# Two f32 scratch tiles of an attention block become bf16 (attention and mixture of experts on eight cores)

## The chip, the cores and the metric

The kernel runs on the 8 cores of one Trainium2 chip. Every core has the engines TensorE (PE; PEld is its weight load), VectorE (DVE), ScalarE (ACT), GpSimd (POOL) and SyncE (SP), each with an instruction stream of its own that it works through in order. The metric is the device time in microseconds of the slowest core; smaller is better.

## The reference

A layer on x of (2, 8192, 1024), 16384 tokens, cut to what matters:

```python
xn = layernorm(x)
# attention inside each token: 16 heads, 64 channels; scores are a 64 x 64 outer product
Q = (xn @ Wq + bq).reshape(b, s, 16, 64) / 8
K = (xn @ Wk + bk).reshape(b, s, 16, 64)
V = (xn @ Wv + bv).reshape(b, s, 16, 64)
scores = where(upper triangle, -inf, Q[..., :, None] * K[..., None, :])
attn = (softmax(scores) * V[..., None, :]).sum(-1)
s = attn.reshape(b, s, 1024) @ Wo + bo
# experts: the first choice sees xn, the second sees xn + 0.5 * (first result)
p = softmax(xn @ gate_W + gate_b);  (v1, v2), (e1, e2) = top_k(p, 2)
eo1 = (relu(xn @ W1[e] + b1[e]) @ W2[e] + b2[e])  selected by e1
eo2 = the same on xn + 0.5 * eo1,                 selected by e2
out = x + s * silu(layernorm(xn + v1 * eo1 + v2 * eo2) * gamma + beta)
```

The attention is no matrix product: for each token and head a 64 x 64 lower triangle of products of two numbers is formed, put through an exponential, summed along its rows, and summed again with weights V.

## The kernel before

Each core takes 2048 tokens, in two halves (`mp`) of 1024, which are 8 tiles of 128 tokens (tokens on partitions) and 2 blocks of 512. A half goes through: layernorm and gate per tile (`emit_p0_tile`), a barrier, a first sweep over the 8 experts and 2 blocks (`emit_moe_unit`, 16 units), the tiles' input for the second choice (`emit_p3_tile`), a second sweep of 16 units, a barrier, and the epilogue (output projection, second layernorm, gating, store). Every expert is computed for all tokens and selected by a mask column.

A unit is: 16 groups of 8 matmuls for the hidden layer (each group followed by a ReLU on ScalarE into `hstg`), then 128 matmuls with W2, whose 8 PSUM banks DVE adds into `acc`. W1 comes in four quarters through two slots of `w1s`, W2 of an expert (`w2res`) in two halves. Both are loaded by DMAs in POOL's queue: the quarters 2 and 3 in the middle of the unit, the quarters 0 and 1 of the next unit at its end, behind them, when the expert changes, W2 first (`prefetch`).

The attention is worked off in between: `drain(k)` issues the next k iterations (one head of one tile each, and after 16 heads a transposition of the result). A unit of the first sweep calls drain(1) after the first 8 hidden groups, then issues the W1 quarters 2 and 3, drain(1), the other 8 groups, drain(2) before the W2 matmuls, the DVE additions, the prefetch, drain(2). The second sweep has 1, 1, 1 and 0. Each half has 128 iterations; what the first sweep leaves is issued between the sweeps and beside the P3 tiles, and the rest in the second sweep.

An iteration (`emit_attn_iter`, L442) cuts the triangle into the four diagonal 16 x 16 blocks together ("B", 1024 elements a partition) and three rectangles below the diagonal (256, 512 and 768 elements). For each of the four:

- `smult`: POOL multiplies q by k (bf16, both broadcast) into `sS`
- `expb`: ScalarE puts the exponential of sS into `sE`
- `maskb` (B only): DVE multiplies sE by the bf16 tile `cmask`, in place
- `denom`: DVE reduces sE along its rows
- `vmult`: POOL multiplies sE by v (bf16) into `sW` (bf16)
- `numer`: DVE reduces sW along its rows

Four small DVE operations join the parts, and the quotient goes into `sA`. The order in which the parts are issued is written out (L537 on): score multiplies B and 1, exponential B, mask, denominator B, score multiply 2, value multiply B, and so on. sS, sE and sW have three slots each, taken in turn. Waits are set by a tracker from what each operation reads and writes. In the profile an operation bears the line of the helper that records it: L32 is a product or sum of two tiles (`TT`), L36 the scalar-and-tile form, L39 a tile with a scalar, L46 an activation, L50 a reduction, L62 a matmul, L148 a DMA.

After the second sweep sS serves again: the epilogue keeps the gamma and beta rows, replicated over the partitions, in it (`grep`, `brep`).

Of the kernel before, what the change touches and what calls it, by code (L numbers as in the profile page):

```python
# [9 lines left out]
F32 = mybir.dt.float32  # L10
BF16 = mybir.dt.bfloat16
# [153 lines left out]
def build_program(TOK, dbg=False):  # L165
# [40 lines left out]
    sb = lambda n, s, d=F32: es.enter_context(nc.sbuf_tensor(n, list(s), d))  # L206
# [22 lines left out]
    qt = sb("qt", (128, 2, D), BF16)  # L229
    kt = sb("kt", (128, 2, D), BF16)  # L230
    vt = sb("vt", (128, 2, D), BF16)
    sS = sb("sS", (128, 3, 1024), F32)
    sE = sb("sE", (128, 3, 1024), F32)
    sA = sb("sA", (128, D), F32)
    atstg = sb("atstg", (128, D), BF16)
    w1s = sb("w1s", (128, 2, 4, 1024), BF16)
# [721 lines left out]
```

How the kernel before makes its waits and increments, by code:

```python
    def _wait(self, we, src):  # L86
        kind, name, cnt = src
        if kind == "d":
            cnt = self.dma_cnt[name]
        key = (we, kind, name)
        if self.hwm.get(key, -1) >= cnt:
            return
        self.hwm[key] = cnt
        sem = self.sem[name] if kind == "e" else self.dma_sem[name]
        self.stream[we].append(lambda eng, sem=sem, cnt=cnt: eng.wait_ge(sem, cnt))
# [35 lines left out]
        def run(eng, emits=tuple(emits), sem=sem):  # L131
            n = len(emits)
            for i, em in enumerate(emits):
                inst = em(eng)
                if i == n - 1:
                    inst.then_inc(sem, 1)
# [10 lines left out]
        def run(eng, out=out, in_=in_, sem=sem):  # L147
            eng.dma_start(out, in_).then_inc(sem, 16)
# [16 lines left out]
def build_program(TOK, dbg=False):  # L165
# [694 lines left out]
        tr.barrier()  # L860
        if PH < 6:
            continue
        emit_epilogue_pre()
        for t in range(NT):
            emit_epilogue_tile(mp, t)
        tr.barrier()
    if tr.dma_cnt["out"] > 0:
        tr.stream["sync"].append(
            lambda eng, sem=tr.dma_sem["out"], v=tr.dma_cnt["out"]: eng.wait_ge(sem, v))
    with nc.Block() as block:
        @block.tensor
```

## Time and profile before

| | us |
|---|---|
| median of 3 runs | 8309.95 |
| the runs | 8334.65, 8309.95, 7971.77 |
| profiled execution | 7736.15 |
| its span on the slowest core | 7734.5 |
| PE busy in the span | 4488.7 (58%) |
| DVE busy | 3435.7 (44%) |
| POOL busy | 2968.6 (38%) |
| ACT busy | 1783.9 (23%) |

The profile is one execution, on the slowest of the eight cores; times in it are microseconds from the start of the span, and durations of single instructions are nanoseconds. No engine is busy the whole span, so what sets the end is to be read from who waits for whom. Idle time of an engine off the path costs nothing. A group of instructions is shown as line, engine, operation, output<-inputs, shapes and count, then busy time, mean of one, the idle time ahead of them and what ended it. A chain of waits is followed back from the last instruction; "issue" in it is time in which the profile shows no wait.

### The profile page before, as it was taken

The page shows a single profiled execution, that of the slowest core. Times are in us where ns is not written, and L with a number is a line of the kernel's source. Part 1 is how long each engine was busy: PE and PEld are TensorE (multiplying, and loading weights), DVE is VectorE, ACT ScalarE, POOL GpSimd, SP SyncE. Part 2 cuts the span into 40 slices and gives each one's busy share as a digit, 9 for nine tenths or more (in the row PEclk, how much of TensorE's full clock was granted, in tenths as well). Part 3 has the DMA queues.
Part 4 walks back from the last instruction along what each step waited for, and adds up shares of the span by engine and source line. Part 5 has one row for each costly group of instructions (what it writes and reads, how often), then busy time and mean ns, then how long its engine had stood idle before and what let it go on. Part 6 is the DMA issues. An engine that isn't in the chain of part 4 may idle for free.

```text
span 7734.5 us, 71341 instructions; the slowest of 8 cores (7690.8 to 7734.5 us)
## 1 busy us (share of the span) xinstructions
PE 4488.7 (58%) x18368; PEld 1875.8 (24%) x18368; DVE 3435.7 (44%) x4505; ACT 1783.9 (23%) x2850; POOL 2968.6 (38%) x2472
## 2 busy tenths in 40 slices
PE   3556555656524666688435565555664346667883
PEld 0222222222211233233112222222221122323331
DVE  2266455646744344100622663666467443440007
ACT  2122122222222222111022231322222222221111
POOL 0356455646644333100003663656466443330000
PEclk9878778878756888899657787777786578888996
DMA  0433423353123434554204334233431233444442
GB/s 25 79 63 67 72 49 56 66 89 67 22 56 59 74 66 72 94 87 77 61 27 81 61 67 81 41 67 67 77 67 22 56 66 67 77 81 84 81 72 65
DMA packets 245761, 504.20 MB, mean 65 GB/s; under 512 B 9519, under 2 KB 9780, under 8 KB 245380
## 3 DMA queue, kind: packets, MB, share of 16 engines
q0 software_dynamic: 230032, 457.48, 34.6%
q1 hardware_dynamic: 15348, 42.17, 1.7%
q8 instruction: 175, 2.87, 0.1%
q14 instruction: 206, 1.69, 0.1%
HBM read 944.22 MB, written 12.58 MB: 124 GB/s over the span
## 4 chain that ended last, share of the span: by engine, by line
PE 52%; DMA 18%; issue 11%; DVE 9%; POOL 5%; ACT 4%; POOLq 0%; DVEq 0%; ACTq 0%; SPq 0%
PE pb L62 50%; DMA w1s<-wmoe 14%; DMA qkvw<-wqkv 4%; POOL sS L32 3%; POOL sW L32 2%; DVE sE L32 2%; PE pb L65 1%; DVE scA L58 1%; ACT sE L46 1%; DVE acc L36 1%; DVE rtmp L50 1%; ACT scA L46 1%; DVE scA L32 1%; ACT hstg L46 1%; DVE scD L32 1%
## 5 line engine op out<-in xcount | busy, mean ns | idle before, releaser
L62 PE MATMUL pb<-xnT,w1s 128*128 128x512 bf16 x8192 | 2022.8, 413 | 1941.6 <-DMA w1s<-wmoe 1478.9
L32 POOL TENSOR_TENSOR sW<-sE,vt 128x1024 bf16<-128x1024 f32 (+3 forms) x1024 | 1409.7, 1398 | 2054.8 <-DVE sE L32 2054.8
L62 PE MATMUL pb<-w2res,hstg 128*128 128x512 bf16 x8448 | 1875.9, 384 | 266.9 <-DMA hstg<-atspill 186.4
L62 PEld LDWEIGHTS pb<-xnT,w1s 128*128 128x128 bf16 x8192 | 847.6, 105 | 3110.9 <-issue 2311.7
L46 ACT ACTIVATE sE<-sS,atst 128x1024 f32<-128x1024 f32 (+3 forms) x1024 | 805.9, 822 | 2077.3 <-POOL sS L32 1761.9
L32 POOL TENSOR_TENSOR sS<-qt,kt 128x1024 f32<-128x1024 bf16 (+3 forms) x1024 | 1267.4, 1262 | 0.6
L46 ACT ACTIVATE hstg<-pb,b1s 128x512 bf16<-128x512 f32 x1024 | 701.0, 686 | 2419.1 <-PE pb L62 2418.6
L62 PEld LDWEIGHTS pb<-w2res,hstg 128*128 128x128 bf16 x8448 | 829.9, 99 | 1313.1 <-issue 359.2
L32 DVE TENSOR_TENSOR sE<-sE,cmask_s 128x1024 f32<-128x1024 f32 x256 | 312.3, 1220 | 1401.5 <-ACT sE L46 1401.3
L36 DVE SCALAR_TENSOR_TENSOR acc<-pb,w2sc,acc 128x512 f32<-128x512 f32 x256 | 171.5, 743 | 1282.1 <-PE pb L62 1282.1
L50 DVE TENSOR_REDUCE rtmp<-sW 128x16 f32<-128x256 bf16 (+2 forms) x768 | 527.0, 686 | 169.1 <-POOL sW L32 130.2
L50 DVE TENSOR_REDUCE rtmp<-sE 128x16 f32<-128x256 f32 (+2 forms) x768 | 519.1, 676 | 0.2
L148 POOL DMA_DIRECT2D w2res<-wmoe x64 | 57.9, 905 | 1144.1 <-DVE w2sc L39 585.9
L148 POOL DMA_DIRECT2D w1s<-wmoe x256 | 195.7, 768 | 738.3 <-PE pb L62 686.9
L50 DVE TENSOR_REDUCE npart<-sW 128x64 f32<-128x1024 bf16 x256 | 312.3, 1220 | 287.5 <-POOL sW L32 287.5
L62 PE MATMUL pb<-qkvw,xnT 128*128 128x512 bf16 x768 | 267.6, 514 | 226.3 <-DMA qkvw<-wqkv 224.4
L32 DVE TENSOR_TENSOR dpart<-dpart,rtmp 128x48 f32<-128x48 f32 x256 | 362.9, 1418 | 0.0
L50 DVE TENSOR_REDUCE dpart<-sE 128x64 f32<-128x1024 f32 x256 | 312.3, 1220 | 26.8 <-DVE sE L32 0.5
L148 POOL DMA_DIRECT2D qkvw<-wqkv x96 | 68.0, 710 | 524.9 <-PE pb L62 500.6
L36 DVE SCALAR_TENSOR_TENSOR acc<-pb,oh1s,acc 128x512 f32<-128x512 f32 x224 | 150.0, 743 | 119.4 <-PE pb L62 119.4
L62 PEld LDWEIGHTS pb<-qkvw,xnT 128*128 128x128 bf16 x768 | 86.5, 121 | 403.0 <-issue 375.0
L65 PE MATMUL pb<-identf_s,scD 128*128 128x128 f32 x128 | 44.7, 444 | 237.0 <-DVE scD L36 223.8
(87 smaller groups left out, 1658.1 us busy)
## 6 DMA issues: line engine op xcount, KB each, us to landing
w1s<-wmoe POOLq DMA_DIRECT2D x256, 1024.0 KB, 12.2
w2res<-wmoe POOLq DMA_DIRECT2D x64, 2048.0 KB, 15.7
qkvw<-wqkv POOLq DMA_DIRECT2D x96, 512.0 KB, 5.7
xls<-x SPq DMA_DIRECT2D x48, 512.0 KB, 3.9
out<-scD SPq DMA_DIRECT2D x16, 512.0 KB, 3.0
atspill<-atstg SPq DMA_DIRECT2D x16, 256.0 KB, 4.4
w2res<-wo POOLq DMA_DIRECT2D x2, 2048.0 KB, 15.7
hstg<-atspill SPq DMA_DIRECT2D x16, 256.0 KB, 3.3
```

What stands on the lines that cost most here:

```text
L32: return lambda e, out=out, a=a, b=b, op=op: e.tensor_tensor(out, a, b, op)
L36: e.scalar_tensor_tensor(out, in0, s, in1, op0, op1)
L46: e.activation(out, a, f, bias=bias, scale=scale)
L50: e.tensor_reduce(out, a, AX.X, op, negate=neg, apply_absolute_value=absv)
L58: return lambda e, out=out, a=a: e.reciprocal(out, a)
L62: e.matmul(out, l, r, start=st, stop=sp)
L65: return lambda e, out=out, a=a, ident=ident: e.transpose(out, a, ident)
L148: eng.dma_start(out, in_).then_inc(sem, 16)
```

## The change

The two tiles `sS` and `sE` are declared as bf16 instead of f32. Nothing else is edited; all operations that write or read the two tiles follow their type: the score multiplies write bf16, the exponentials read and write bf16, the mask multiply reads and writes bf16 with a bf16 mask, the denominators and the value multiplies read bf16, and the replicated gamma and beta rows of the epilogue are kept in bf16.

```diff
     qt = sb("qt", (128, 2, D), BF16)
     kt = sb("kt", (128, 2, D), BF16)
     vt = sb("vt", (128, 2, D), BF16)
-    sS = sb("sS", (128, 3, 1024), F32)
-    sE = sb("sE", (128, 3, 1024), F32)
+    sS = sb("sS", (128, 3, 1024), BF16)
+    sE = sb("sE", (128, 3, 1024), BF16)
     sA = sb("sA", (128, D), F32)
```

## Rows read from the trace of the kernel before

**Rows 1.** Waits of PE: waiting line, releaser: us in total, times, longest.
```profile
PE pb L62 <- DMA w1s<-wmoe: 1478.9, 90, 40.2
PE pb L62 <- ACT hstg L46: 340.5, 76, 19.2
```

**Rows 2.** Chain of waits, 1000 to 1230: start us, us, what.
```profile
1134.11 1.15 ACT sE L46
1135.35 1.24 DVE sE L32
...
1143.61 8.40 DMA w1s<-wmoe
...
1152.51 15.60 PE pb L62 x64
...
1198.59 25.08 DMA w1s<-wmoe
```

**Rows 3.** Timeline of POOL, 1100 to 1122: start, us, instructions [idle before <-releaser].
```profile
1103.66 2.12 POOL L32 TENSOR_TENSOR sW<-sE,vt 128x1024 bf16<-128x1024 f32 x1 [7.47 <-DVE sE L32]
...
1107.16 3.38 POOL L32 TENSOR_TENSOR sW<-sE,vt 128x256 bf16<-128x256 f32 x3
1110.50 3.48 POOL L32 TENSOR_TENSOR sS<-qt,kt 128x1024 f32<-128x1024 bf16 x3
1115.40 2.12 POOL L32 TENSOR_TENSOR sW<-sE,vt 128x1024 bf16<-128x1024 f32 x1 [1.42 <-DVE sE L32]
```

**Rows 4.** Timeline of DVE in the same stretch.
```profile
1111.52 0.96 DVE L32 TENSOR_TENSOR dpart<-dpart,rtmp 128x48 f32<-128x48 f32 x1
...
1113.62 0.45 DVE L32 TENSOR_TENSOR sA<-npart,dpart 128x64 f32<-128x64 f32 x1
1113.99 1.21 DVE L32 TENSOR_TENSOR sE<-sE,cmask_s 128x1024 f32<-128x1024 f32 x1
```

**Rows 5.** Chain of waits, whole span: first and last of 128 mask multiplies.
```profile
325.16 1.24 DVE sE L32
...
6981.69 1.23 DVE sE L32
```

**Rows 6.** Timeline of POOL: W2 loads at 1190 (first sweep) and 3259 (second).
```profile
1190.60 0.96 POOL L148 DMA_DIRECT2D w2res<-wmoe  x1 [0.50 <-PE pb L62]
1197.72 0.87 POOL L148 DMA_DIRECT2D w2res<-wmoe  x1 [6.17 <-PE pb L62]
...
3258.91 0.87 POOL L148 DMA_DIRECT2D w2res<-wmoe  x1 [12.93 <-PE pb L62]
```

**Rows 7.** Busy by stretch: us, PE, PEld, DVE, ACT, POOL, PEclk, DMA share, GB/s.
```profile
1198.00:1224.00 26.00, 0.00 (x0) 0.00 (x0) 19.66 (x27) 6.41 (x8) 23.25 (x20) 0.54 1.09 185
```

**Rows 8.** The page's costliest groups: POOL's two kinds, all four widths together.
```profile
L32 POOL TENSOR_TENSOR sW<-sE,vt 128x1024 bf16<-128x1024 f32 (+3 forms) x1024 | 1409.7, 1398 | 2054.8 <-DVE sE L32 2054.8
...
L32 POOL TENSOR_TENSOR sS<-qt,kt 128x1024 f32<-128x1024 bf16 (+3 forms) x1024 | 1267.4, 1262 | 0.6
```

**Rows 9.** Groups by line with shapes kept apart: busy us, mean ns, idle before.
```profile
L46 ACT ACTIVATE hstg<-pb,b1s 128x512 bf16<-128x512 f32 x1024 | 701.0, 686 | 2419.1 <-PE pb L62 2418.6
L32 POOL TENSOR_TENSOR sW<-sE,vt 128x1024 bf16<-128x1024 f32 x256 | 543.6, 2123 | 2054.8 <-DVE sE L32 2054.8
L32 POOL TENSOR_TENSOR sS<-qt,kt 128x1024 f32<-128x1024 bf16 x256 | 490.6, 1916 | 0.6
...
L50 DVE TENSOR_REDUCE dpart<-sE 128x64 f32<-128x1024 f32 x256 | 312.3, 1220 | 26.8 <-DVE sE L32 0.5
L50 DVE TENSOR_REDUCE npart<-sW 128x64 f32<-128x1024 bf16 x256 | 312.3, 1220 | 287.5 <-POOL sW L32 287.5
L32 DVE TENSOR_TENSOR sE<-sE,cmask_s 128x1024 f32<-128x1024 f32 x256 | 312.3, 1220 | 1401.5 <-ACT sE L46 1401.3
...
L46 ACT ACTIVATE sE<-sS,atst 128x512 f32<-128x512 f32 x256 | 183.3, 716 | 2.9 <-ACT sE L46 0.6
...
L39 DVE TENSOR_SCALAR scA<-scA 128x1024 f32<-128x1024 f32 x16 | 11.1, 694 | 20.1 <-ACT scA L46 20.1
```

## The prediction

> **What bounds the kernel now.** I read the waits of TensorE first, then the chain of waits in order of time over one stretch, then the timelines of GpSimd (POOL) and VectorE (DVE) there, and last how often the chain's pattern returns. The waits [rows 1] show that TensorE stands still 1478.9 us for the W1 quarters and 340.5 us for the ReLU results. In the chain of one MoE unit [rows 2] the reader should follow: TensorE has used up the first two W1 quarters, ScalarE has done its eight ReLUs, and only then the exponential of attention iteration a starts (1134.11), then the mask multiply (1135.35), then POOL's four value multiplies, and behind them in POOL's queue the W1 transfer (1143.61, 8.40 us). TensorE goes on at 1152.51. So of some 18 us of standstill about 9.5 us are one attention iteration that happens to stand ahead of a DMA issue in POOL's queue. The second kind of standstill is that on ReLU: ScalarE's first ReLU of the next unit stands behind the exponentials of iterations e and f.
>
> How such a pair runs is in POOL's timeline [rows 3]: value multiply B at 1103.66, the same in the next iteration at 1115.40, thus 11.74 us for an iteration. POOL works through it without a gap except 1.42 us, in which the mask multiply of the second iteration runs. DVE's timeline [rows 4] shows why the mask starts no earlier: the 48-element add at 1111.52 takes 0.95 us and ends when POOL's first score multiply (1110.50, 1.92 us by rows 9) ends; the product into sA ends at 1114.07, the end of POOL's three score multiplies (1110.50 + 3.48 = 1113.98). So these little DVE operations wait for POOL's instruction boundaries, and the mask starts at 1113.99. An iteration on the path is therefore POOL's eight multiplies plus one mask.
>
> In the chain over the whole span 128 of the 256 mask multiplies appear, from 325.16 to 6981.69 [rows 5]: I counted them from the chain in stretches of 100 us. 48 of them precede a W1 transfer of about 8 us by less than 14 us; 22 are the second of a pair in front of a ReLU; the other 58 are first of a pair, in the six iterations left over after the first sweep, or beside the P3 tiles.
>
> A third place is the reload of W2. In the first sweep POOL issues its first half behind iterations c and d, at 1190.60, only 7.1 us ahead of the second half at 1197.72 [rows 6]; a later reload with no attention ahead of it has POOL idle 12.93 us between the two. From 1198 on the DMA engines are full (share 1.09, TensorE idle, granted clock 0.54 [rows 7]) until W1 lands 25.08 us after its issue [rows 2]. There are 12 such late reloads (six in each half of the tokens); what makes the first half earlier moves the landing by the same time.
>
> **The change part by part.** sS and sE become bf16; no instruction, wait or transfer is added or moved, and both tiles shrink by half. Three kinds of operation see another type.
>
> *Mask multiply (DVE).* Now 1220 ns for 1024 elements [rows 9], one element per cycle. No bf16 product of two tiles stands in the trace. Its bounds: 1220 ns (nothing gained) and 694 ns, the row of the one-input TENSOR_SCALAR over the same 1024 elements, a DVE operation that visibly runs at twice the rate. I take 694: all three operands are now contiguous and 16 bits wide, so each element needs half the bytes. Saving 0.526 us. The Trainium skill's page "VectorE: DVE Perf Modes" (section "The perf-mode tier table") says that a bf16 tensor_tensor gets two elements per cycle and a tensor_reduce never more than one; from its 1224 ns for 2048 elements I would estimate the same saving. No row here shows the first half; the second agrees with rows 9, where a reduction over bf16 and one over f32 both take 1220 ns.
>
> *Reductions (DVE).* Nothing, by those two rows. *Exponentials (ScalarE).* Nothing: writing bf16 is no dearer (686 ns for a 512-wide bf16 result from PSUM against 716 ns for the f32 exponential [rows 9]); reading bf16 is not shown, and I bound it at zero since the time goes with the elements.
>
> *POOL's multiplies.* Value multiplies read f32 sE and bf16 v and write bf16: mean 1398 ns. Score multiplies read two bf16 and write f32: mean 1262 ns [rows 8]. Both touch 8 bytes an element, yet differ by 136 ns, 0.544 us over four. After the change both read bf16, bf16 and write bf16. Either the f32 input costs the difference (then the value multiplies come down by 0.544 us an iteration), or the bf16 output does (then the score multiplies go up by as much). Between these ends I take the first: afterwards the value multiplies have exactly the input types of the score multiplies, so the sS row is the nearest for both, and only the store differs from it. The Trainium skill's "GPSIMD Engine Reference" (section "Instruction dispatch") speaks against a gain: a two-input body takes at most one operand per cycle from a shared read port, so elements count and not bytes; by it alone POOL would gain nothing. The rows do not agree fully, since 2123 and 1916 ns [rows 9] have equal element counts.
>
> The sum, in us against the profiled execution (7736.15, of which the span is 7734.5):
> - masks on the chain: 128 x 0.526 = 67.3.
> - value multiplies on the chain: in the 22 second ones of a pair only the widest comes before the ReLU (2123 - 1916 = 0.207), 4.6; in the other 106 all four, 106 x 0.544 = 57.7.
> - late reloads: iterations c and d end 2 x (0.526 + 0.544) = 2.14 earlier, 12 times: 25.7. The cover is POOL's lateness of about 6 us (12.93 against 6.17 idle), so it holds.
>
> Together 155, to 7581, or 2.0%. What is late next: in a pair DVE reaches the 48-element add 1.0 us after POOL's first score multiply began [rows 3, 4]; three quicker value multiplies make that about 1.3, still inside its 1.92, so no boundary is missed. If it were, each iteration would lose the next, shorter multiply, about 0.6 us. Iterations that run under the W2 matmuls gain nothing. The f32 tiles multiplied with the gamma and beta copies that live in sS keep their price: today's mask already multiplies an f32 tile with a bf16 one, at 1220 ns.
>
> The median of the three runs shown is 8309.95, 574 above the profiled execution, and they spread from 7971.77 to 8334.65. The saving is in waits whose length does not hang on the matmuls, so I take the same 155 off the median: 8155.
>
> **Rivals.**
> 1. *POOL's time goes by elements alone.* For it: the counts of the two kinds are equal and stay so, and 136 ns could come from the broadcast patterns, which differ. Against: form B has rows of 16 elements and the others longer ones, yet the value multiplies are dearer by the same 11% at B alone (2123 to 1916) and over all four (1398 to 1262). Masks alone then: 67.3 + 12 x 1.05 = 80 us, 8230 on the median's scale, 1.0%. The rule of the GPSIMD page above would give this time.
> 2. *The bf16 output costs.* Score multiplies rise by 0.544 over four: 58 x 0.544 = 32 where all four are on the path, 70 x 0.136 = 10 where only the last one precedes the DMA or the ReLU, 24 x 0.544 = 13 in the reloads, 55 in all; 80 - 55 leaves 25 us, 8285.
> 3. *POOL goes by bytes.* 6 instead of 8 bytes: a quarter off both, 1.4 and 1.26 us an iteration. The gain in POOL's part would be some 58 x 2.66 + 48 x 1.7 + 22 x 0.9 = 256, and 24 x 2.66 = 64 in the reloads, with the masks 387. But POOL would be through its eight multiplies in 8.0 us instead of 10.6, and DVE comes to its first little add 7.9 us after value multiply B began (1103.66 to 1111.52 [rows 3, 4]) and has three more operations then; so DVE would set the pair, and I let it take back a quarter: some 300 us, 8010. Against it: equal bytes, unequal rows.
> 4. *Slower.* The place is again the score multiplies: a conversion to bf16 of their result on POOL. On the chain and in the reloads they count as 70 x 0.25 + 58 + 24 = 100 iterations, so the gain of 80 from the masks is eaten when the four rise by 0.8 us (16% of 4 x 1.262), and 2% are lost when they rise by 2.35 us (47%): about 8465. Against it: the value multiplies write bf16 already and are only 11% dearer.
> 5. *The mask stays at one element per cycle.* Then 62.3 + 24 x 0.544 = 75 us, 8235. For it: no row shows a bf16 product of two tiles; against it: the TENSOR_SCALAR row shows that DVE has a faster rate.
>
> **How the numbers follow.** Forecast 0.55, rivals 1 to 5 0.16, 0.07, 0.12, 0.05 and 0.05. About 2% is what a measurement of this kernel can tell from no change, and my forecast lies on that line; I give it 0.28 beyond and 0.27 within: a count along the chain leaves out a second path that may end just behind it (less gain) as well as iterations off the chain that free an engine sooner (more). With rival 3: faster 0.40, within 2% 0.55, slower 0.05. The change alone I expect between 25 and 300 us less. The range must also hold the spread of runs of one kernel: the top is 8310 less 25, about 8290; the bottom is the profiled execution less some 200, 7540.
>
> **What the profile would show.** Mask row: near 690 ns. The sW rows: 1916 ns at 1024 elements, a mean of 1262. The pair's distance 11.74 to about 10.7. TensorE's wait for W1 from 1479 to about 1390, for ReLU from 340 to about 300. An unchanged sS row refutes rivals 2 to 4. I am wrong if POOL's rows move the other way, if the mask still takes 1220, or if the pair's distance shrinks and the waits of TensorE do not.

## The result and the profile after

Over 37 runs of each kernel the changed one has a median of 7876.52 us against 8018.03 before. In some executions, of either kernel, the cores of one die or of both show a lower clock and the time is some per cent longer: all ratios and single times below leave these out, and only the row of `e7_vmult_bcast` and the waits of `e9_w1_first` and `e10_four_slots` are read from one. The ratio to before is then 0.9902, 95% interval [0.9883, 0.9921]. The profiled execution took 7662.42 us against 7736.15, with a span of 7660.8. The change is worth 1.0%, some 75 us. I had forecast 155.

The page of the changed kernel, its costliest groups (busy us, mean ns of one, then the idle time ahead), which answer to [rows 8, 9]:

```profile
L32 POOL TENSOR_TENSOR sW<-sE,vt 128x1024 bf16<-128x1024 bf16 (+3 forms) x1024 | 1404.4, 1392 | 1972.4 <-DVE sE L32 1881.3
...
L32 POOL TENSOR_TENSOR sS<-qt,kt 128x1024 bf16<-128x1024 bf16 (+3 forms) x1024 | 1267.0, 1261 | 0.7
L46 ACT ACTIVATE sE<-sS,atst 128x1024 bf16<-128x1024 bf16 (+3 forms) x1024 | 805.6, 822 | 1962.9 <-POOL sS L32 1649.8
L32 DVE TENSOR_TENSOR sE<-sE,cmask_s 128x1024 bf16<-128x1024 bf16 x256 | 175.8, 687 | 1440.4 <-ACT sE L46 1440.3
...
L50 DVE TENSOR_REDUCE dpart<-sE 128x64 f32<-128x1024 bf16 x256 | 312.4, 1220 | 26.8 <-DVE sE L32 0.5
```

One row of five has moved. The mask multiply fell from 1220 to 687 ns. POOL's value multiplies read half the bytes and still take a mean of 1392 ns (1398 before); its score multiplies write half the bytes and take 1261 (1262); the exponentials take 822, as before, and the reductions stay at 1220.

POOL's timeline for a pair of iterations in the unit that answers to [rows 3] (start, us, instructions [idle before <-releaser]), and under it DVE's, to [rows 4]:

```profile
1093.62 2.11 POOL L32 TENSOR_TENSOR sW<-sE,vt 128x1024 bf16<-128x1024 bf16 x1 [7.80 <-DVE sE L32]
...
1097.12 3.37 POOL L32 TENSOR_TENSOR sW<-sE,vt 128x256 bf16<-128x256 bf16 x3
1100.45 3.48 POOL L32 TENSOR_TENSOR sS<-qt,kt 128x1024 bf16<-128x1024 bf16 x3
1104.81 2.12 POOL L32 TENSOR_TENSOR sW<-sE,vt 128x1024 bf16<-128x1024 bf16 x1 [0.89 <-DVE sE L32]
```

```profile
1101.46 0.96 DVE L32 TENSOR_TENSOR dpart<-dpart,rtmp 128x48 f32<-128x48 f32 x1
...
1103.56 0.45 DVE L32 TENSOR_TENSOR sA<-npart,dpart 128x64 f32<-128x64 f32 x1
1103.93 0.68 DVE L32 TENSOR_TENSOR sE<-sE,cmask_s 128x1024 bf16<-128x1024 bf16 x1
```

The distance of the pair is 11.19 us (1104.81 - 1093.62) instead of 11.74, and the whole difference is POOL's gap, 0.89 instead of 1.42. The small adds of DVE end, as before, where one of POOL's multiplies ends.

The chain ahead of the W1 transfer in the next unit, answering to [rows 2]:

```profile
1124.29 1.15 ACT sE L46
1125.53 0.70 DVE sE L32
...
1133.24 8.61 DMA w1s<-wmoe
...
1142.20 16.23 PE pb L62 x64
```

From the exponential to the issue of the transfer it is 8.95 us instead of 9.50; 0.55 us less, again one mask.

Where the 75 us came off can be read at marks in POOL's timeline: the first W2 load of the second sweep in the first half (at 2375 and 2346), of the first sweep in the second half (4086 and 4063), and of its second sweep (6223 and 6154). Before, then after:

```profile
2374.89 1.83 POOL L148 DMA_DIRECT2D w2res<-wmoe  x2
...
4085.82 1.75 POOL L148 DMA_DIRECT2D w2res<-wmoe  x2 [376.60 <-DVE w2sc L39]
...
6222.57 1.84 POOL L148 DMA_DIRECT2D w2res<-wmoe  x2
```

```profile
2345.55 1.83 POOL L148 DMA_DIRECT2D w2res<-wmoe  x2
...
4062.64 1.75 POOL L148 DMA_DIRECT2D w2res<-wmoe  x2 [377.58 <-DVE w2sc L39]
...
6153.77 1.83 POOL L148 DMA_DIRECT2D w2res<-wmoe  x2
```

Up to its second sweep the first half gained 29.3 us; from 4085.82 up to its second sweep, the second half gained 45.6 (2136.75 against 2091.13). The two second sweeps with what follows them, from the first mark to the second and from the third to the end, came out within some 6 us of their old length. So the gain lies in the first sweeps and the stretch behind them, where 110 of the 128 masks on the chain of before are, 55 in each half. (On the mean of the eight cores the two stretches gained 28 and 38 us.)

### The profile page after: what moved, and what is told of

Its sections match the earlier page's. It is cut to its first block, busy times and chain, and to the rows that moved or that the text cites. A ratio compares the mean times of both kernels' runs of the same rounds, so it can differ in the third digit from the quotient of the medians.

```text
span 7660.8 us, 71341 instructions; the slowest of 8 cores (7617.4 to 7660.8 us)
## 1 busy us (share of the span) xinstructions
PE 4462.9 (58%) x18368; PEld 1870.3 (24%) x18368; DVE 3300.6 (43%) x4505; ACT 1784.3 (23%) x2850; POOL 2963.5 (39%) x2472
## 4 chain that ended last, share of the span: by engine, by line
PE 52%; DMA 18%; issue 11%; DVE 9%; POOL 5%; ACT 4%; POOLq 0%; DVEq 0%; ACTq 0%; SPq 0%
PE pb L62 51%; DMA w1s<-wmoe 14%; DMA qkvw<-wqkv 4%; POOL sS L32 3%; POOL sW L32 2%; PE pb L65 1%; DVE scA L58 1%; ACT sE L46 1%; DVE sE L32 1%; DVE acc L36 1%; DVE rtmp L50 1%; ACT scA L46 1%; DVE scA L32 1%; ACT hstg L46 1%; DVE scD L32 1%
## 5 line engine op out<-in xcount | busy, mean ns | idle before, releaser
L62 PE MATMUL pb<-xnT,w1s 128*128 128x512 bf16 x8192 | 2005.2, 410 | 1911.6 <-DMA w1s<-wmoe 1462.2
L32 POOL TENSOR_TENSOR sW<-sE,vt 128x1024 bf16<-128x1024 bf16 (+3 forms) x1024 | 1404.4, 1392 | 1972.4 <-DVE sE L32 1881.3
L32 POOL TENSOR_TENSOR sS<-qt,kt 128x1024 bf16<-128x1024 bf16 (+3 forms) x1024 | 1267.0, 1261 | 0.7
L46 ACT ACTIVATE sE<-sS,atst 128x1024 bf16<-128x1024 bf16 (+3 forms) x1024 | 805.6, 822 | 1962.9 <-POOL sS L32 1649.8
L32 DVE TENSOR_TENSOR sE<-sE,cmask_s 128x1024 bf16<-128x1024 bf16 x256 | 175.8, 687 | 1440.4 <-ACT sE L46 1440.3
L50 DVE TENSOR_REDUCE rtmp<-sE 128x16 f32<-128x256 bf16 (+2 forms) x768 | 519.2, 676 | 0.2
L50 DVE TENSOR_REDUCE npart<-sW 128x64 f32<-128x1024 bf16 x256 | 312.3, 1220 | 285.8 <-POOL sW L32 285.8
L50 DVE TENSOR_REDUCE dpart<-sE 128x64 f32<-128x1024 bf16 x256 | 312.4, 1220 | 26.8 <-DVE sE L32 0.5
L32 DVE TENSOR_TENSOR npart<-npart,rtmp 128x48 f32<-128x48 f32 x256 | 179.8, 702 | 0.0
```

The costliest lines, as they stand in the source:

```text
L32: return lambda e, out=out, a=a, b=b, op=op: e.tensor_tensor(out, a, b, op)
L46: e.activation(out, a, f, bias=bias, scale=scale)
L50: e.tensor_reduce(out, a, AX.X, op, negate=neg, apply_absolute_value=absv)
L62: e.matmul(out, l, r, start=st, stop=sp)
```

## The experiments

All kernels are compared with the kernel before, run on the same chip. The theory after the result was: the whole gain is the mask multiply at twice the rate, and POOL's prices don't follow the type of an element. The rival was that a part comes from narrower scores or exponentials on POOL or ScalarE.

### One tile alone

`e1_sE_only`:

```diff
-    sS = sb("sS", (128, 3, 1024), BF16)
+    sS = sb("sS", (128, 3, 1024), F32)
     sE = sb("sE", (128, 3, 1024), BF16)
```

> Only sE becomes bf16, sS stays f32. Mask theory (the whole gain is the mask multiply at about 690 instead of 1220 ns; POOL's and ScalarE's prices don't follow the type): ratio to before 0.990, mask about 687 ns, the multiplies into sW 2117 ns at 1024 elements as in the changed kernel, distance of a pair of iterations 11.2 us. Rival (part of the gain comes from the score tile, read or written in bf16): ratio 0.993 to 0.997.

Measured: ratio 0.989 [0.987, 0.9909], the whole gain. `e2_sS_only` is the reverse:

```diff
     sS = sb("sS", (128, 3, 1024), BF16)
-    sE = sb("sE", (128, 3, 1024), BF16)
+    sE = sb("sE", (128, 3, 1024), F32)
```

> Only sS becomes bf16, sE stays f32. Mask theory: ratio 1.000, mask 1220 ns, score multiplies 1916 ns at 1024 elements, exponential 1144 ns. Rival (the narrower scores help POOL or ScalarE): ratio 0.995 or below with one of these rows lower.

Measured: ratio 0.9997 [0.998, 1.0014]. Groups by line of the kernel with sE alone in bf16, and below of that with sS alone:

```profile
L32 POOL TENSOR_TENSOR sW<-sE,vt 128x1024 bf16<-128x1024 bf16 x256 | 541.9, 2117 | 1953.2 <-DVE sE L32 1854.3 <-ACT sE L46 98.9
L32 POOL TENSOR_TENSOR sS<-qt,kt 128x1024 f32<-128x1024 bf16 x256 | 490.2, 1915 | 0.6
```

```profile
L32 POOL TENSOR_TENSOR sW<-sE,vt 128x1024 bf16<-128x1024 f32 x256 | 543.5, 2123 | 2066.2 <-DVE sE L32 2066.2
L32 POOL TENSOR_TENSOR sS<-qt,kt 128x1024 bf16<-128x1024 bf16 x256 | 490.6, 1916 | 0.5
...
L46 ACT ACTIVATE sE<-sS,atst 128x1024 f32<-128x1024 bf16 x256 | 293.1, 1145 | 806.3 <-POOL sS L32 507.5 <-DVE dpart L32 298.8
```

Over both kernels each of POOL's multiplies has been seen with either type on the side that changes, and neither moved by more than 6 ns at 1024 elements. ScalarE reads bf16 at 1145 ns for 1024 elements, no faster than f32 (1144 in the kernel before). The declaration of sS in bf16 is worth nothing in time.

### The mask, undone and doubled

`e3_mask_f32` leaves both tiles in bf16 and widens the mask tile:

```diff
-    cmask_d = din("cmask", (128, 1024), BF16)
+    cmask_d = din("cmask", (128, 1024))
...
-    cmask = sb("cmask_s", (128, 1024), BF16)
+    cmask = sb("cmask_s", (128, 1024))
```

> The changed kernel with the mask tile held in f32, so that one input of the mask multiply is four bytes wide; everything else stays bf16. Mask theory: the mask multiply goes back to about 1220 ns and the ratio to 1.000, although sS and sE are bf16. Rival (something else of the bf16 tiles gives the time): ratio stays at 0.990 to 0.995. Second rival (two bf16 of three operands are enough for the double rate): mask 690 ns, ratio 0.990.

Measured: ratio 1.0021 [0.9959, 1.0082]; the gain is gone. The mask's group by line:

```profile
L32 DVE TENSOR_TENSOR sE<-sE,cmask_s 128x1024 bf16<-128x1024 bf16 x256 | 312.3, 1220 | 1411.6 <-ACT sE L46 1411.4
```

The view names one type for the inputs; the second input is the f32 mask here. Two bf16 operands of three are not enough. The Trainium skill's "VectorE: DVE Perf Modes" (section "What auto-detection actually checks") asks for every tensor to be 16 bits wide; this row and the 687 ns of the changed kernel agree with it.

`e8_no_mask` takes the mask out altogether:

```diff
-        maskb(); denom("B")
+        denom("B")
```

> The changed kernel without the mask multiply: the diagonal blocks are summed unmasked, so this leaves out the causal mask inside them. It doubles the cut that the change made: by the count along the chain (128 masks there, 24 in the late reloads) each 0.526 us taken from a mask was worth 80 us, and 75 were measured. Another 0.687 us (and some 0.1 us for one hop between engines) should be worth 98 to 120 us more: ratio 0.975 to 0.978, a pair's distance of about 10.4 us. Rival (a second path stands close behind the one through the mask): ratio 0.985 or above.

Measured: ratio 0.9737 [0.97, 0.9773]. Against 0.9902 that is 0.0165 of about 7736, or 128 us for a further 0.687 us a mask; against the 0.989 of `e1_sE_only`, measured in the same series, it is 118. With the hop between engines of about 0.1 us, which goes too, I had expected 98 to 120, and the interval of this ratio alone is 28 us to either side. So the mask stands on the path about as often as the chain of waits says, and no second path stands close behind it.

### What POOL's multiplies cost

The value multiplies remained 11% dearer than the score multiplies with all types equal. What still differs is the pattern: q has a step of zero in the innermost dimension, sE is read straight through. `e5_vmult_swapped` tests the order of the inputs:

```diff
-            tr.op("gp", TT(w3, e3, vv, Alu.mult),
+            tr.op("gp", TT(w3, vv, e3, Alu.mult),
```

> The changed kernel with the two inputs of POOL's value multiplies in the other order (v first, sE second); what is computed is the same. The score multiplies have the operand with a step of zero in the innermost dimension first. Pattern theory (what costs 2117 against 1915 ns at 1024 elements is which patterns the inputs have, not their order): sW stays at 2117 ns. Order theory (a first input that is read straight through is dear): sW falls to about 1915 ns.

`e6_smult_flat` gives the score multiplies an input that is read straight through (cm is the mask tile in the shape of the block):

```diff
-            tr.op("gp", TT(o3, qv, kv, Alu.mult), reads=[rq, rk],
+            tr.op("gp", TT(o3, cm, kv, Alu.mult), reads=[rq, rk, ("cmask",)],
```

> The changed kernel with the mask tile, read straight through, in place of the broadcast q in POOL's score multiplies: the scores are then k times the mask, so the result is not that of the reference. Pattern theory (an input whose innermost step is zero is cheaper to read): sS rises from 1915 to about 2117 ns at 1024 elements and the time rises, since three of these multiplies stand in a pair: ratio to before about 1.000. Rival (value multiplies are dear because their input was just written by another engine, or because of the slots of sW): sS stays at 1915 ns.

`e7_vmult_bcast` gives the value multiplies the broadcast q:

```diff
-            _, _, vv = qkv_aps(tag)
+            qv, _, vv = qkv_aps(tag)
...
-            tr.op("gp", TT(w3, e3, vv, Alu.mult),
+            tr.op("gp", TT(w3, qv, vv, Alu.mult),
```

> The changed kernel with the broadcast q in place of sE in POOL's value multiplies: the weights are then q and not the exponentials, so the result is not that of the reference; waits and outputs stay. Pattern theory: sW falls from 2117 to about 1915 ns at 1024 elements and from 1392 to 1261 on average, and the time falls by what the forecast had put on these multiplies (106 x 0.52 and 22 x 0.2, and 24 x 0.52 in the reloads, some 70 us): ratio to before 0.981. Rival (the price belongs to the output tile or to the place in the order): sW stays at 2117 ns, ratio 0.990.

The group that each edit aims at, in this order (e5, e6, e7):

```profile
L32 POOL TENSOR_TENSOR sW<-vt,sE 128x1024 bf16<-128x1024 bf16 x256 | 540.0, 2109 | 1966.3 <-DVE sE L32 1868.3 <-ACT sE L46 98.0
```

```profile
L32 POOL TENSOR_TENSOR sS<-cmask_s,kt 128x1024 bf16<-128x1024 bf16 x256 | 545.0, 2129 | 0.5
```

```profile
L32 POOL TENSOR_TENSOR sW<-qt,vt 128x1024 bf16<-128x1024 bf16 x256 | 487.8, 1906 | 2190.8 <-DVE sE L32 2097.2 <-ACT sE L46 93.6
```

Order: no (2109). Pattern: yes, in both directions; the score multiply rises from 1915 to 2129, the value multiply falls from 2117 to 1906. With dearer score multiplies one run took 7731.34 us, against 7649.06 for the swapped order, which does the work of the changed kernel, and 7756.82, 7762.01 and 7825.20 for the kernel before: most of the gain of the mask is used up. `e7_vmult_bcast` gave a price alone; `e7b_vmult_bcast` is the same kernel, for its time:

> The kernel with the broadcast q in place of sE in POOL's value multiplies again, now timed: its sW multiplies take 1906 instead of 2117 ns, a mean 0.134 us less, 0.53 us for the four of an iteration, which is the saving that the forecast had put on them. The weights are q and not the exponentials, so the result is not that of the reference. If the forecast's count along the chain was right and only the price was wrong: 106 x 0.53 + 22 x 0.21 + 24 x 0.53, 73 us below the changed kernel, ratio to before 0.981. If the count was too high as well, because a part of these multiplies on the chain is hidden behind VectorE's reductions or the transfers: 30 to 40 us, ratio 0.985 to 0.987.

Measured: 7604.54, 7607.07 and 7615.22 us, against 7735.48 and 7786.93 of the kernel before in the same series: 0.977 to 0.984. The changed kernel itself was not run in this series; its runs elsewhere lie about 7670, as does `e12_kq_layout` below, so 55 to 70 us came off for 0.53 us an iteration, where the forecast's way of counting gives 73. POOL's timeline of a pair there:

```profile
1085.59 1.91 POOL L32 TENSOR_TENSOR sW<-qt,vt 128x1024 bf16<-128x1024 bf16 x1 [8.90 <-DVE sE L32]
...
1096.25 1.91 POOL L32 TENSOR_TENSOR sW<-qt,vt 128x1024 bf16<-128x1024 bf16 x1 [0.89 <-DVE sE L32]
```

A distance of 10.66 us: just what I had forecast for the change itself. The count was right or somewhat too high, which these few runs can't tell apart, and the price was wholly wrong.

`e12_kq_layout` seeks the cheap pattern in a kernel that computes the same: the blocks are stored with the query innermost, so that k and v have the step of zero there (the mask is transposed, and the reductions step).

```diff
-            return flat.rearrange("p (q k) -> p q k", q=16), flat
+            return flat.rearrange("p (k q) -> p k q", q=16), flat
...
+            e3 = e3.rearrange("p b k q -> p b q k" if tag == "B" else "p k q -> p q k")
```

> The changed kernel with the blocks of sS, sE and sW stored with the query index innermost, the mask tile transposed to fit: computes the same. In the score multiplies k now has the step of zero innermost, in the value multiplies v has it and sE is still read straight through; the reductions step over 16 elements. Theory (an input with step zero innermost is what makes a multiply cheap on POOL): sS stays at 1915 ns, sW falls from 2117 to about 1915 ns, and if VectorE's reductions keep 1220 ns the ratio is that of the kernel with the broadcast q, 0.981 to 0.987. Rival (an input that is read straight through over the whole width is what makes it dear): sW stays near 2117 ns, ratio 0.990 or more if the stepping reductions cost more.

Measured: 7669.86 and 7675.09 us, the same as the changed kernel. Its groups by line:

```profile
L50 DVE TENSOR_REDUCE dpart<-sE 128x64 f32<-128x1024 bf16 x256 | 510.8, 1995 | 26.8 <-DVE sE L32 0.5
L50 DVE TENSOR_REDUCE npart<-sW 128x64 f32<-128x1024 bf16 x256 | 510.6, 1995 | 35.3 <-POOL sW L32 6.6
L32 POOL TENSOR_TENSOR sS<-qt,kt 128x1024 bf16<-128x1024 bf16 x256 | 490.3, 1915 | 0.8
L32 POOL TENSOR_TENSOR sW<-sE,vt 128x1024 bf16<-128x1024 bf16 x256 | 489.6, 1913 | 2095.2 <-DVE sE L32 2000.3 <-ACT sE L46 95.0
```

The value multiply is at 1913 ns although sE is still read straight through, so what makes a multiply cheap in these kernels is one input with an innermost step of zero. But reductions that step over 16 elements (32 bytes) take 1995 instead of 1220 ns, and DVE gives the gain back.

### What the W1 wait is made of

`e9_w1_first` issues W1 quarter 2 ahead of the iteration that it stood behind:

```diff
-        drain(1)
         emit_w1_dma(e, 2)
+        drain(1)
         emit_w1_dma(e, 3)
         drain(1)
```

> The changed kernel with W1 quarter 2 issued ahead of the attention iteration that stood before it in POOL's queue, and quarter 3 behind that iteration. If the place of the issue in the queue is what TensorE waits for and nothing stands close behind, some 8 us go in each of about 48 units: ratio to before about 0.94. Second-path theory (ScalarE's ninth ReLU stands behind the exponentials of two iterations, which end only some 2 us after the W1 quarter lands today): TensorE's wait for W1 falls by several hundred us, its wait for the ReLU results rises by nearly as much, ratio 0.975 to 0.985.

Measured: one run, 7650.10 us, against 7756.82, 7762.01 and 7825.20: a ratio of 0.978 to 0.986. The swapped order of the last section, which does the work of the changed kernel, took 7649.06 us in the same series, so the earlier issue gained nothing that one run can show, and the 0.94 of a place in POOL's queue alone is out. TensorE's waits there:

```profile
PE pb L62 <- ACT hstg L46: 984.0, 126, 18.3
PE pb L62 <- DMA w1s<-wmoe: 771.9, 60, 42.7
```

The wait for W1 fell by about 690 us from 1462.2 in the changed kernel, and that for the ReLU rose by 640 from 340.4; on each of the eight cores they lie between 628 and 772 and between 961 and 1019. The standstill has two ends close to each other, POOL's queue with the transfer in it, and ScalarE's queue with the exponentials of two iterations in it; moving one shows the other.

`e10_four_slots` uses room that the narrower tiles leave (they give back 12 KB of each partition, and the three new slots take 6):

```diff
-    sS = sb("sS", (128, 3, 1024), BF16)
+    sS = sb("sS", (128, 4, 1024), BF16)
...
-        SP = {"B": base % 3, 1: (base + 1) % 3, 2: (base + 2) % 3, 3: (base + 3) % 3}
+        SP = {"B": 0, 1: 1, 2: 2, 3: 3}
...
-        smult("B"); smult(1)
+        smult("B"); smult(1); smult(2); smult(3)
         expb("B")
```

(sE and sW likewise.)

> The changed kernel with a fourth slot for sS, sE and sW, which the narrower tiles leave room for, so that POOL issues all four score multiplies of an iteration ahead of its value multiplies and ScalarE's four exponentials don't wait for the mask in between. Theory (TensorE waits for one iteration's chain at two places): the third score multiply (1.47 us) leaves the chain ahead of some 48 W1 transfers, and the ReLU of 22 units no longer waits for a second mask and a value multiply (about 4 us): 70 + 88, ratio to before 0.970. Rival (the order of POOL's work doesn't matter, since POOL's sum of multiplies stays): 0.988 to 0.992.

Measured: 7486.61 and 7523.20 us against 7735.48 and 7786.93, which is 0.961 to 0.973 whichever are taken. Its waits, W1 down by 88 us from the changed kernel and ReLU by 73, where 70 and 88 were expected:

```profile
PE pb L62 <- DMA w1s<-wmoe: 1374.3, 86, 41.3
PE pb L62 <- ACT hstg L46: 267.9, 79, 13.7
```

`e11_spread` has the four slots and lays both queues out anew:

```diff
+        for hch in range(4):
+            hgroup(hch)
+        emit_w1_dma(e, 2)
+        drain(dq[0])
+        for hch in range(4, 8):
+            hgroup(hch)
+        drain(dq[1], lambda: emit_w1_dma(e, 3))
+        for hch in range(8, 12):
+            hgroup(hch)
+        drain(dq[2])
+        for hch in range(12, HCH):
+            hgroup(hch)
+        drain(dq[3])
```

(dq is 1, 1, 1, 2 and 1 behind the prefetch in the first sweep, 0, 1, 1, 1, 0 in the second; the function given to drain is called between the score and the value multiplies.)

> As the kernel with four slots, and with the attention spread over a unit: W1 quarter 2 is issued after the first four hidden groups, quarter 3 between the score and the value multiplies of the iteration after the eighth group, and the iterations stand behind groups 4, 8 and 12, before the W2 matmuls (two) and behind the prefetch (one), instead of 8 (two), before W2 (two) and behind the prefetch (two). Theory (both standstills come from the place of the iterations in the queues of POOL and ScalarE): the wait for W1 outside the W2 reloads nearly goes, and a ReLU waits 3 to 5 us at each iteration instead of some 18 us twice a unit: ratio 0.93 to 0.95. Rival (the sum of POOL's work in the first sweep, six iterations of 11.2 us in a unit of some 90, is already the bound): not below 0.965.

Measured: 6994.91, 6996.56 and 7011.20 us, against 7735.48, the fastest of before in the same series: 0.904 to 0.906. It is better than I expected, and the rival's bound of 0.965 is out. TensorE's waits, and its timeline over one unit:

```profile
PE pb L62 <- DMA w1s<-wmoe: 970.8, 86, 42.4
PE pb L62 <- ACT hstg L46: 317.2, 143, 7.6
```

```profile
1015.85 13.04 PE L62 MATMUL pb<-xnT,w1s 128*128 128x512 bf16 x47 [4.98 <-DVE acc L36]
1033.57 9.27 PE L62 MATMUL pb<-xnT,w1s 128*128 128x512 bf16 x32 [4.68 <-ACT hstg L46]
1044.64 3.61 PE L62 MATMUL pb<-xnT,w1s 128*128 128x512 bf16 x15 [1.80 <-ACT hstg L46]
1051.25 8.75 PE L62 MATMUL pb<-xnT,w1s 128*128 128x512 bf16 x32 [3.00 <-DMA w1s<-wmoe]
1060.93 27.79 PE L62 MATMUL pb<-w2res,hstg 128*128 128x512 bf16 x125 [0.93 <-ACT hstg L46]
```

No standstill in this unit is longer than 5 us, where there had been two of some 18; the longest wait for a ReLU in the whole span is 7.6 us, and most of the wait for W1 that is left is that of the W2 reloads. What went is the wait for W1 in the middle of a unit: 817 us in the changed kernel, on the mean of the eight cores, and about 170 here. The wait for the ReLU is in sum nearly what it was, 317.2 against 340.4 us, in 143 pieces instead of 76. This is the best version found; the bf16 tiles serve it by the room they free. Two things were not run: the new order with three slots, and four slots with f32 tiles.

## Why the prediction was wrong, step by step

*What bounds the kernel* was read rightly. TensorE waits at two places for one attention iteration, POOL's multiplies and one mask make its length, and DVE's small adds are tied to the ends of POOL's multiplies: the pair shrank by the mask (11.74 to 11.19), the W1 chain by the same, and `e11_spread`, with the same operations, a fourth slot and another order of issue, took most of the standstill at W1 away.

*The mask term* was right: 0.526 us forecast, 0.533 measured (1220 - 687). With the share of the reloads it came to 80 us, and the whole change measured some 75. Undone, it takes everything back (`e3_mask_f32`); carried on, it gives some 120 us more (`e8_no_mask`).

*The reloads* behaved about as said, for the masks alone: the first half of W2 was issued 7.1 us ahead of the second [rows 6] and is now issued 8.2 us ahead,

```profile
1179.84 0.96 POOL L148 DMA_DIRECT2D w2res<-wmoe  x1 [0.52 <-PE pb L62]
1188.05 0.88 POOL L148 DMA_DIRECT2D w2res<-wmoe  x1 [7.25 <-PE pb L62]
```

two masks' worth, and not the 2.14 us that included the multiplies. That the landing moves by the same time does not show in this one unit, where TensorE stood still for 27.36 us before and 28.24 after:

```profile
1224.17 15.59 PE L62 MATMUL pb<-xnT,w1s 128*128 128x512 bf16 x64 [27.36 <-DMA w1s<-wmoe]
```

```profile
1215.37 15.48 PE L62 MATMUL pb<-xnT,w1s 128*128 128x512 bf16 x64 [28.24 <-DVE npart L32]
```

(The name behind the second arrow is that of the last step before it. In the code these matmuls wait for W1 and for the additions into `acc`, and the additions were done by 1191.31.) It shows in the sum of the standstills at the reloads of both first sweeps, on the mean of the eight cores: 335 us before (336 and 337 in `e2_sS_only` and `e3_mask_f32`, whose mask takes 1220 ns too), 327 in the changed kernel and 321 in `e1_sE_only`. The forecast's share for the masks was 12 x 1.05 = 13 us.

*POOL's multiplies* are the step that failed: a saving of 0.544 us an iteration was put on them, and the rows show 0.02 (4 x 6 ns). I chose the end of the bounds at which the f32 input costs the 136 ns between the two rows [rows 8], and booked 57.7 + 4.6 us for it, and 24 x 0.544 = 13 in the reloads: 75 of the 155. The rows moved by 6 ns at the widest form. The two rows that I compared differ in two respects, the types and the patterns, and I let the types explain all of it. My argument against the patterns (the same 11% at form B with rows of 16 elements and over all forms) was worthless: the innermost step is zero for q at every width, so the ratio had to be the same. `e6_smult_flat` and `e7_vmult_bcast` show the price going with the pattern in both directions. The Trainium skill's "GPSIMD Engine Reference" (section "Instruction dispatch"), which counts operands taken per cycle, was the rule to follow on types, and the rows agree with it (2123 before and 2117 after, 1916 and 1915 ns); on why an innermost step of zero is cheaper it says nothing. Rival 1, with its 80 us, was the case that came, and I had given it 0.16.

*The count* of the value multiplies held about: `e7b_vmult_bcast` got 55 to 70 of the 73 us that the same count gives.

*The waits expected afterwards* were not met. I had said 1390 us for W1 and 300 for the ReLU; the rows are

```profile
PE pb L62 <- DMA w1s<-wmoe: 1462.2, 94, 42.1
PE pb L62 <- ACT hstg L46: 340.4, 76, 18.1
```

against 1478.9 and 340.5 [rows 1]. One core is too coarse for 1%, since the cores of one execution differ by 100 us in the wait for W1; the mean of the eight cores shows more. The wait for W1 fell there from 1506 to 1476 us and that for the ReLU from 346 to 341: 36 us, where I had put 129 on the two. A part of the gain went by a way I had not booked. In a unit without a reload DVE's additions came late before, because iterations c and d ran over; now they wait for TensorE. The first matmuls of the next unit, before and after:

```profile
1099.84 3.61 PE L62 MATMUL pb<-xnT,w1s 128*128 128x512 bf16 x16 [1.91 <-DVE acc L36]
```

```profile
1089.60 3.61 PE L62 MATMUL pb<-xnT,w1s 128*128 128x512 bf16 x16 [0.95 <-DVE acc L36]
```

On the mean of the eight cores this wait for the additions fell from 14 to 5 us. The wait for the iterations left over after the first sweep (releaser DVE sA) fell from 194 to 185, that beside the P3 tiles (DVE scD) from 224 to 216, and both did so on every core. These five names hold 62 of the 69 us by which the mean span fell, 26 of them in waits that I had not named.

*The number.* 8155 was the saving taken off the median of three runs; the median of the 37 runs was 7876.52, and that of before in the same series 8018.03. The time lay in the range, which says little, since the range was made wide enough for the spread of single runs; the change itself was half of what I forecast. It also fell inside the 2%, to which I had given 0.55.

## What to carry to other kernels

When a type changes, ask of each operation separately whether its price goes by bytes or by elements: of the three engines that touched these tiles only DVE's product of two tiles changed, and only with all three operands in 16 bits (those of an f32 tile with the gamma and beta rows, now bf16, stayed at 1225 to 1226 ns). A price difference between two rows may be booked on a cause only if the rows differ in nothing else; here one row of a swapped pattern would have saved half the sum. And a wait that names a transfer may be made by what stands ahead of its issue in a queue: a fourth slot and a new order of issue were together worth some nine times the change of type.

## What the hardware showed that I had not expected

- A GpSimd multiply of two tiles is about 10% cheaper when one input has an innermost step of zero: 1906 to 1916 ns against 2109 to 2129 for 1024 elements, with that input first or second, and with a bf16 or an f32 output.
- A DVE reduction that steps over 32 bytes costs 1995 instead of 1220 ns for 1024 bf16 elements.
- With four slots and the iterations spread, the mask multiply was often not quick at all. Its durations in `e11_spread` (min, median, max):

```profile
L32 DVE TENSOR_TENSOR sE<-sE,cmask_s x256: 674/1970/2083, 333.5 to 6270.2; 128x1024 bf16<-128x1024 bf16 x128
```

There POOL's score multiplies are running when the mask comes up: the mask at 1030.19 in the unit above takes 2.08 us and ends 0.56 us behind the four score multiplies (1026.81 + 4.90), about its own length. In the changed kernel POOL stands still then, and the mask runs at 687. The 48-element add does the same: in this trace it takes 3.63 us under four score multiplies, and 0.20 where POOL runs no multiply:

```profile
1005.78 3.63 DVE L32 TENSOR_TENSOR dpart<-dpart,rtmp 128x48 f32<-128x48 f32 x1
...
1024.59 0.20 DVE L32 TENSOR_TENSOR dpart<-dpart,rtmp 128x48 f32<-128x48 f32 x1
```

The Trainium skill's "SBUF — State Buffer" (section "Who interferes with whom") has it that a DVE operation with two SBUF inputs contends with a GpSimd operation that reads SBUF, by an exclusive lock; these durations, and the small adds that end with POOL's multiplies [rows 3, 4], agree. That the 1970 ns are waiting but for the mask's own length was not tried by itself.
